# LayerNorm's negated mean and variance plus epsilon as operations with a scalar on a table of two columns, in a kernel of two cross-attentions and two expert layers

**Profile.** How to read it: one execution, slowest core, us unless ns; L and a number is a source line. 1 busy time by engine, 2 the same in 40 slices (tenths; PEclk the granted TensorE clock), 3 DMA queues, 4 the chain that set the end, 5 groups by cost and what they waited for, 6 DMA issues and landing times.

```text
span 228.8 us, 4242 instructions
## 1 busy us (share of the span) xinstructions
PE 223.0 (97%) x1389; PEld 165.9 (73%) x1389; DVE 162.6 (71%) x483; ACT 150.5 (66%) x376; POOL 126.1 (55%) x127
## 2 busy tenths in 40 slices
PE   7999999999999999999999999999999999999994
PEld 3686766884978898888535553588888778888883
DVE  3599993888847954498958991626876966668684
ACT  2579999996377268443776698895647546363551
POOL 2736849692087908998420006319999400995521
PEclk9999999999999999999999999999999999999999
DMA  6990000000039917500600000035000004600002
GB/s 190 229 295 7 0 3 0 3 0 1 6 115 253 388 52 222 130 3 4 218 3 3 3 3 4 0 148 226 0 0 0 3 0 138 233 1 4 23 0 69
DMA packets 10172, 17.04 MB, mean 74 GB/s; under 512 B 3715, under 2 KB 5540, under 8 KB 9766
## 3 DMA queue, kind: packets, MB, share of 16 engines
q1 hardware_dynamic: 9926, 16.45, 23.1%
q10 hardware_dynamic: 224, 0.32, 0.4%
HBM read 16.08 MB, written 0.62 MB: 73 GB/s over the span
## 4 chain that ended last, share of the span: by engine, by line
PE 75%; ACT 7%; POOL 6%; DMA 5%; issue 2%; DVE 1%; SPq 1%; POOLq 0%
PE psum L1189 11%; PE psum L1192 10%; PE psum L1190 10%; PE psum L1279 4%; PE psum L1365 4%; PE psum L1367 4%; PE psum L1366 4%; PE psum L1478 3%; PE psum L1421 3%; PE psum L1267 3%; ACT prob L758 3%; POOL w_lo L655 3%; PE psum L1357 2%; PE psum L1443 2%; POOL act_s L712 2%
## 5 line engine op out<-in xcount | busy, mean ns | idle before, releaser
L712 POOL TENSOR_TENSOR act_s<-act_s,spread 128x512 f32<-128x512 f32 x35 | 44.5, 1293 | 14.9 <-DMA spread<-cw 7.8
L1189 PE MATMUL psum<-xT_hi,w_hi 128*128 128x512 f32 x108 | 44.3, 411 | 0.0
L1192 PE MATMUL psum<-xT_lo,w_hi 128*128 128x512 f32 x108 | 42.8, 396 | 0.0
L1190 PE MATMUL psum<-xT_hi,w_lo 128*128 128x512 f32 x108 | 42.6, 395 | 0.0
L807 ACT CAST q<-psum 128x512 fp32r<-128x512 f32 x35 | 20.6, 588 | 22.9 <-PE psum L1367 18.7
L1019 DVE TENSOR_TENSOR q<-psum,q 128x512 fp32r<-128x512 f32 x35 | 24.0, 688 | 15.8 <-ACT q L807 15.4
L661 POOL TENSOR_TENSOR rstd<-vareps,minus_half 128x4 f32<-128x4 f32 x8 | 8.1, 1014 | 47.8 <-DVE vareps L921 47.7
L797 ACT ACTIVATE act_s<-psum 128x512 f32<-128x512 f32 x39 | 22.7, 600 | 12.8 <-PE psum L1192 8.8
L1162 DVE TENSOR_REDUCE neg_max<-psum 128x2 f32<-128x308 f32 x64 | 25.9, 470 | 5.4 <-PE psum L1421 5.1
L712 POOL TENSOR_TENSOR hid<-hid,spread 128x512 f32<-128x512 f32 x13 | 16.5, 1296 | 16.8 <-DMA spread<-cw 14.2
L758 ACT ACTIVATE prob<-psum,neg_max 128x154 f32<-128x154 f32 x64 | 24.2, 430 | 0.8 <-DVE neg_max L963 0.6
(11 more groups left out here) (174 smaller groups left out, 464.2 us busy)
## 6 DMA issues: line engine op xcount, KB each, us to landing
spread<-cw SPq DMA_DIRECT2D x16, 256.0 KB, 4.7
spread<-cw SPq DMA_DIRECT2D x6, 512.0 KB, 5.5
w_src<-in_w SPq DMA_DIRECT2D x2, 1152.0 KB, 5.2
w_src<-in_w SPq DMA_DIRECT2D x1, 2304.0 KB, 11.3
spread<-cw SPq DMA_DIRECT2D x8, 128.0 KB, 3.1
w<-in_w SPq DMA_DIRECT2D x1, 576.0 KB, 6.7
out<-X SPq DMA_DIRECT2D x4, 128.0 KB, 1.8
wv<-in_wv SPq DMA_DIRECT2D x2, 192.0 KB, 4.8
```

The source lines that it names most:

```text
L712: pool.tensor_tensor(g, g, spread[:, slot, :], ALU.mult).then_inc(weighed, 1)
L1189: pe.matmul(dst, w_hi, xT_hi[:, b, :], start=True, stop=False)
L1190: pe.matmul(dst, w_lo, xT_hi[:, b, :], start=False, stop=False)
L1192: return pe.matmul(dst, w_hi, xT_lo[:, b, :], start=False, stop=True)
```

**Starting point.**

| what | us |
|---|---|
| time, median of 3 runs (lowest to highest) | 231.01 (230.37 to 232.49) |
| the profiled execution, its own time | 230.61 |
| the profiled execution, its span | 228.8 |
| TensorE matmuls (PE) busy | 223.0 |
| TensorE weight loads (PEld) busy | 165.9 |
| VectorE (DVE) busy | 162.6 |
| ScalarE (ACT) busy | 150.5 |
| GpSimd (POOL) busy | 126.1 |

**Task.**

```python
def _layernorm(x, axis=-1, eps=1e-05):
    m = jnp.mean(x, axis=axis, keepdims=True)
    v = jnp.var(x, axis=axis, keepdims=True)
    return (x - m) / jnp.sqrt(v + eps)

# x is (2, 512, 128). Each sublayer sees the normalised stream:
# sublayer 0: cross-attention, 8 heads of 64, plus a bias
# sublayer 1: 16 experts of width 64, top 4 of 2 groups of 4, and a shared expert of width 128
# sublayer 2: cross-attention, 16 heads of 8
# sublayer 3: 8 experts of width 256, top 2, and a shared expert of width 256
...
```

**Modification.** The table loses its third column, and the setting of that column at the start goes. The two reductions that wrote `neg_mean` and `vareps` become two operations of a tensor with a scalar: times -1.0, and plus epsilon. The table shrinks from 96 to 64 bytes on each partition, so every tile declared behind it lies 32 bytes lower. The values are the same, and so are the order of the steps and the semaphores, but for the one count of the removed setting.

```diff
@@ -315,7 +315,7 @@
         stats = sb("stats", [P, B, T, 6])
-        mv = sb("mv", [P, B, T, 3])
+        mv = sb("mv", [P, B, T, 2])
         vareps = sb("vareps", [P, B, T])
@@ -897,7 +897,6 @@
             dve.memset(act_s[:, 0, :], 0.0).then_inc(idle_ready, 1)
-            note(dve.memset(mv[:, :, :, 2], EPS))
@@ -915,10 +914,10 @@
                     settle()
                     for t in range(T):
-                        note(dve.bn_aggr(mv[:, b, t, 0:2], stats[:, b, t, :]))
+                        note(dve.bn_aggr(mv[:, b, t, :], stats[:, b, t, :]))
                     settle()
-                    note(dve.tensor_reduce(neg_mean[:, b, :], mv[:, b, :, 0:1], AX, ALU.add, negate=True))
-                    dve.tensor_reduce(vareps[:, b, :], mv[:, b, :, 1:3], AX, ALU.add).then_inc(var_ready, 1)
+                    note(dve.tensor_scalar(neg_mean[:, b, :], mv[:, b, :, 0], -1.0, None, ALU.mult))
+                    dve.tensor_scalar(vareps[:, b, :], mv[:, b, :, 1], EPS, None, ALU.add).then_inc(var_ready, 1)
```

**Effect.** The kernel needs nearly the same time, 0.26% less.

The changed kernel takes 229.76 us (median of 19 runs, 229.24 to 230.53) where the kernel before, timed beside it, takes 230.37 us (median of 19, its first three runs among them). The ratio is 0.9974, with a 95% interval of 0.9964 to 0.9985: 0.6 us faster.

What follows compares the result with a forecast made beforehand. TensorE was taken to bound the kernel, matmuls busy 223.0 of 228.8 us. LayerNorm gains of about 0.1 us in all, with the move at zero, took 231.01 to 230.9 us, range 229.8 to 232.1.

Steps and rivals of the forecast that it cites:

- the move: All large tiles behind the LayerNorm table lie 32 bytes lower; nothing in the rows charges for position, so put at zero.
- the operations: Eight LayerNorms on VectorE, 0 to 0.1 us each: first on the chain, a tenth of the others' 0 to 0.7 us counted.
- the very row that it quoted: VectorE profile row: an operation with a scalar on four numbers lasted 170 ns reading and writing PSUM; SBUF estimate 60 to 160.
- The removed setting of epsilon: An operation on 8 numbers at the start, said to run while VectorE would have waited for x.
- The rival: VectorE's subtraction for q and like operations a third longer, 8 us, a quarter reaching TensorE: 233.0 us; slower by over 1%: 0.07.
- the subtraction that it named: VectorE's subtraction for q on 512 columns, behind the table: 688 ns each, 24.0 us in 35 operations.

**Why the prediction failed: the move was priced at zero, and the operations were priced the wrong way.**

**What bounds the kernel.** The prediction said that TensorE does, with no wait on LayerNorm to speak of. That held: TensorE is busy for 223.0 of 228.8 us before and 222.1 of 227.5 us after, and its longest wait is 1.4 us at the start in both. But if an engine never waits, only its own rate can move the end, and the prediction did not look at what could change that rate.

**The step that failed.** It compared one VectorE operation on a tile that stays (690 ns) with the same on a tile that moves (688 ns), found no charge for a position, and put the move by 32 bytes at zero. For VectorE this is right: both figures stand after the change. For TensorE it is wrong. In the kernel before, the experts' weights lie 32 bytes modulo 256 away from xT, the operand that streams past them; the change brings them to a multiple of 256 (256 modulo 512). Each matmul on 512 columns is then followed by the next after 228 to 229 ns in place of 233. There are 324 of them, so 1.2 us. This is the main cause of the measured gain, and it is shown both ways. With the old operations and only the tiles at their new places the kernel took 229.21 us against 230.21 (0.9949); with the new operations and the tiles at their old places 230.35 us (1.0005). Moving xT alone by 32 bytes, with all else at its old remainder modulo 512, gave 0.9954, and moving the large tiles alone by 480 bytes gave 0.9952. Putting the weights at multiples of 64 or 128 bytes, at distances of 64 and 128 modulo 256 from xT, gave 1.0000 and 1.0010 and left 233 ns. In each of the quick kernels all the large tiles have their new distance from xT together. That the experts' weights among them are the ones that count is inferred from what these matmuls read; no run moved only them to such a distance.

Neither operand's own start does it. xT lies at the same address in three of the kernels, 32 bytes above its old one; with the weights 64 or 128 modulo 256 away the matmuls kept 233.3 and 231.8 ns, and with the weights at a multiple of 256 they had 228.6. In that last kernel the weights' own remainder modulo 512 is the one of the kernel before.

What stays open is how far the rule reaches. A distance of 0 modulo 512 between xT and the experts' weights was not tried, so the period may be 512 as well as 256. The last layer's down products stream halves of the hidden values, out of the tile of the queries. That tile was at a multiple of 256 (here 0 modulo 512) from their weights before and after, and the middle one of their three matmuls is followed after 229.2 and 226.9 ns. Where the distance became 32 modulo 256 it took 231.9 and 232.7 ns, as the rule would have it; but where it stayed a multiple of 256 while xT was badly placed, it took 231.5 and 232.1. So this distance alone does not set their pace; what else does was not found.

The Trainium skill, "SBUF — State Buffer", section "A bandwidth-pool intuition that's wrong (but worth ruling out)", gives TensorE a second, independent read port for loading weights beside the one for the moving operand. If that is read to mean that the two reads never disturb each other, the distance between the operands would be indifferent; the measured 233 and 228 ns speak against that reading, and the measurement decides.

**The operations.** The prediction estimated 60 to 160 ns for an operation with a scalar on four numbers in on-chip memory and so a gain of 0 to 0.1 us for each LayerNorm. They took 169 and 161 ns (medians) where the reductions took 158 and 151: no gain at all. These are the one-line views (duration min/median/max, first and last start), before and after:

```profile
L920 DVE TENSOR_REDUCE neg_mean<-mv x8: 157/158/158, 5.7 to 170.5; 128x4 f32<-128x4 f32 x8
L921 DVE TENSOR_REDUCE vareps<-mv x8: 150/151/152, 5.8 to 170.5; 128x4 f32<-128x8 f32 x8
```

```profile
L919 DVE TENSOR_SCALAR neg_mean<-mv x8: 169/169/399, 5.4 to 169.8; 128x4 f32<-128x4 f32 x8
L920 DVE TENSOR_SCALAR vareps<-mv x8: 155/161/164, 5.5 to 169.9; 128x4 f32<-128x4 f32 x8
```

The price was to be had from the very row that it quoted, 170 ns for such an operation on PSUM. The removed setting of epsilon gave nothing to be seen either: TensorE is 0.02 us ahead at 14 us, and 0.03 at 45 us.

The new operation also has a cost that the prediction did not name. In each of the cases seen where a GpSimd operation was running at its start, it did not finish before that one did, and the reduction was not held so. In the changed kernel, at 45 us (timeline):

```profile
45.21 0.54 POOL L688 TENSOR_TENSOR prob_n<-prob,row_inv 128x208 f32<-128x208 f32 x1
45.38 0.40 DVE L919 TENSOR_SCALAR neg_mean<-mv 128x4 f32<-128x4 f32 x1
...
45.99 1.02 POOL L661 TENSOR_TENSOR rstd<-vareps,minus_half 128x4 f32<-128x4 f32 x1 [0.24 <-DVE vareps L920]
```

It lasts 0.40 us instead of 0.17, the power behind it starts late, and TensorE is 0.2 us later from 48.6 us on. With the tiles at their old places and the new operations, another one lasted 1.18 us under GpSimd's 1.27 us, where the reduction of the kernel before, under the same GpSimd operation, kept 158 ns. In that run TensorE was 0.21 us behind the kernel before at 14 us, where in the nine other traces it lay between 0.37 us ahead and 0.03 us behind. This agrees with the Trainium skill, "SBUF — State Buffer", section "SBUF: two separate sides": a VectorE operation that uses both ports and a GpSimd operation exclude each other for a whole instruction, whichever starts first. "VectorE: DVE Perf Modes", section "What auto-detection actually checks", of the same Trainium skill counts an operation with one source among those with two ports when source and result lie in SBUF and both have an even number of elements along their outermost dimension; here that number is 4.

**The sum.** In the profiled pair: 1.2 us won by the rate, about 0.2 us lost at 45 us, and 0.4 us won at 107 us by a wait that comes and goes between profiles (with the large tiles moved by 480 bytes it cost 0.46 us, and the median was as good). The medians say 0.6 us for the changed kernel, and 1.0 us for the same places with the old operations. The held operation explains some 0.2 of the 0.4 between them. The rest is not settled: the same new operations with the large tiles 480 bytes up had 0.9962, against 0.9952 with the old operations there, and its interval overlaps that of the changed kernel; at the old places the new operations had 1.0005, which is within the noise. Whether other executions hold the operations of the first sublayer's second batch, as one profile showed, was not traced.

**The number.** 230.9 us was forecast and 229.76 measured. Of the 1.1 us between, 0.6 is the base: the kernel before, at 231.01 us from three runs, has 230.37 us from nineteen. The rest is the gain of 0.6 us that was put at 0.1. That the kernel came out a little faster, as forecast, is luck: the reason given for it, cheaper operations, did not hold, and the reason that made it so was put at zero. The rival, slower by operations at new addresses, was looked for on VectorE and with the wrong sign; the subtraction that it named kept its 688 ns.

**What to carry to other kernels.**

On an engine that is busy all the time, compare the distance from the start of one matmul to the start of the next, line by line, before calling a layout neutral: 4 ns in 233 is invisible in a list of waits and was the main part of the gain here. For such matmuls in a long row, try moving operand and weights an odd multiple of 256 bytes apart and measure it; here 32 unused bytes ahead of one operand, with 480 behind it, gave 0.5% with no change of the work. When a VectorE reduction is replaced by an operation with a scalar, look at what GpSimd runs at that time: the new form may be held for all of GpSimd's operation.

**What the runs showed of the hardware that was not expected.**

- The pace of the matmuls on 512 columns depends on where the large tiles, the experts' weights among them, lie relative to the operand that streams past them. Distances of 32, 64 and 128 modulo 256 gave 231.8 to 233.3 ns from start to start, an odd multiple of 256 gave 228.1 to 228.6 ns, the granted clock being full in all (0.999 or 1.000). Other distances, 0 modulo 512 among them, and what in the chip makes it, were not tried.
- A multiple of 64 or 128 for the weights' own start changed nothing (1.0000 and 1.0010 of before).
- VectorE's forms on 512 columns did not mind a move of 32 bytes: 688 and 690 ns before and after.
- An operation with a scalar on 128x4 numbers lasts 169 ns, 0.40 us when it starts beside a GpSimd operation of 0.54 us, and 1.18 us beside one of 1.27 us; a reduction of the same size beside the same GpSimd operations keeps 0.16 us. In all five cases where it was lengthened, it ended 25 to 27 ns behind GpSimd's operation.
